# A transformer layer on one core: POOL's additions moved into the block of the exps, norm operations behind an addition, and a tile of sums per group of heads

## The diff under test

Pair 0 of a key tile's exps is added at the end of POOL's work of the exps' own block, and pair 1 at the start of the next block; before, both were added in the next block. The special place of the last split, between the two additions of block 7, goes: it stands behind pair 1 and ahead of pair 0, as in the other blocks. The norm operations of blocks 1 and 5 come behind an addition. The bias is added in block 0 in place of block 1. Each group of heads has its own `tile_sum`, and its first addition waits for the sums of two groups back.

```diff
-LAG_BIAS = 17
+LAG_BIAS = 16
...
-        tile_sum = sb("tile_sum", [P, GH, SEQ])
+        tile_sum = [sb(f"tile_sum{g}", [P, GH, SEQ]) for g in range(NG)]
...
-                            if b := at(s, i, LAG_BIAS - 3):
+                            if b := at(s, i, LAG_BIAS - 2):
                                 load_r(b)
...
-                total = tile_sum[:, heads, :]
+                total = tile_sum[g][:, heads, :]
                 if k == 1:
-                    wait(pool, sum_ready, u)
+                    wait(pool, sum_ready, u - 1)
...
             def blocks(s):
                 for i in range(BLOCKS):
-                    e, ei = at(s, i, LAG_EXP + 1), (i - LAG_EXP - 1) % BLOCKS
-                    adds = e and ei % 4 > 0
                     t = (i - LAG_LO) % BLOCKS
-                    splits = t < HT and (h := at(s, i, LAG_LO))
-                    if adds:
-                        add_tiles(e, ei // 4, ei % 4, 0)
+                    if (i - 1) % 4 > 0 and (b := at(s, i, LAG_EXP + 1)):
+                        add_tiles(b, (i - LAG_EXP - 1) % BLOCKS // 4, (i - 1) % 4, 1)
+                    if i == 0 and (b := at(s, i, LAG_BIAS)):
+                        add_bias(b)
                     if i == 4 and (b := at(s, i, LAG_RESID)):
                         add_residual(b)
-                    if splits and t == HT - 1:
-                        split_hidden(h, t)
-                    if adds:
-                        add_tiles(e, ei // 4, ei % 4, 1)
-                    if splits and t < HT - 1:
-                        split_hidden(h, t)
-                    if i == 1 and (b := at(s, i, LAG_BIAS)):
-                        add_bias(b)
+                    if t < HT and (b := at(s, i, LAG_LO)):
+                        split_hidden(b, t)
+                    if i % 4 > 0 and (b := at(s, i, LAG_EXP)):
+                        add_tiles(b, i // 4, i % 4, 0)
                     if i == 5 and (b := at(s, i, LAG_STAT)):
                         inverse_deviation(b, 0)
                     if i == 1 and (b := at(s, i, LAG_STAT2)):
                         inverse_deviation(b, 1)
...
-                    last = mm(ps_m[BLK * j:BLK * (j + 1), 0, :], sum_into[:], tile_sum[:, j, :], start=True, stop=True)
+                    last = mm(ps_m[BLK * j:BLK * (j + 1), 0, :], sum_into[:], tile_sum[g][:, j, :], start=True, stop=True)
```

## The program it belongs to

```python
x = L0_attn_x                                   # (32, 512, 256)
q, k, v = (lowrank(xh, U, V, b) for each)       # xh: x as (b, s, 8, 32)
scores = einsum('bqhd,bkhd->bhqk', q, k) / DH ** 0.5
out = einsum('bhqk,bkhd->bqhd', softmax(scores), v)
x = layernorm(x + out)
h = silu(x @ (w_gate * SCALE).T) * (x @ (w_up * SCALE).T)
x = layernorm(x + h @ (w_down * SCALE).T)
```

## Baseline

| what | before |
|---|---|
| median of 3 runs | 1776.48 us |
| profiled execution, time / span | 1775.5 us / 1773.7 us |
| PE busy | 1675.9 us (94%) |
| POOL busy | 1397.3 us (79%) |
| DVE busy / ACT busy | 1256.5 us (71%) / 1117.8 us (63%) |
| PE busy in 800 to 1000 us | 196.89 of 200 us |
| POOL busy in 800 to 1000 us | 170.69 of 200 us |
| one addition of exps (L413, L417) | 2.39 us |
| the residual (L429) | 2.39 us |
| one split (L447) | 1.29 us |
| the four norm operations (L433 to L442), first start to last end | 1.67 us |

### Its profile

The page is one execution under the profiler, slowest core; times in us unless marked ns, Lnnn a source line. Parts: engine busy times, 40 slices in busy tenths (PEclk is TensorE's granted clock), DMA queues, the critical chain, the costliest instruction groups (busy, mean ns, idle before and its releaser), DMA issues.

```text
span 1773.7 us, 31624 instructions
## 1 busy us (share of the span) xinstructions
PE 1675.9 (94%) x9512; PEld 1090.9 (62%) x9512; DVE 1256.5 (71%) x2422; ACT 1117.8 (63%) x2122; POOL 1397.3 (79%) x903
## 2 busy tenths in 40 slices
PE   5778999999999999999999999999999999999986
PEld 4434666666666666666666666666666666666654
DVE  4665777777777777777777777777777777777643
ACT  0345676666666666666676666667666666766643
POOL 0256988888898888889888888988888889888883
PEclk9889999999999999999999999999999999999999
DMA  4554455455545544554554455455445545544200
GB/s 109 96 102 96 87 121 94 98 105 110 110 95 116 106 93 97 110 113 96 112 114 88 95 113 112 93 113 120 83 98 118 108 98 104 121 89 96 64 25 24
DMA packets 117116, 174.81 MB, mean 99 GB/s; under 512 B 18240, under 2 KB 54720, under 8 KB 116928
## 3 DMA queue, kind: packets, MB, share of 16 engines
q1 hardware_dynamic: 116928, 172.62, 47.3%
HBM read 53.02 MB, written 16.78 MB: 39 GB/s over the span
## 4 chain that ended last, share of the span: by engine, by line
PE 56%; issue 16%; POOL 12%; ACT 7%; DVE 6%; DMA 1%; SPq 1%; POOLq 0%; DVEq 0%; ACTq 0%
PE ps_f L696 10%; PE ps_st L621 9%; PE ps_f L710 9%; PE ps_s L600 8%; PE ps_pv L636 8%; POOL tile_sum L417 4%; POOL x L429 4%; PE ps_m L647 4%; ACT probs L816 3%; POOL hid_lo L447 3%; PE ps_m L678 2%; DVE row_neg L997 2%; ACT x L835 1%; PE ps_m L667 1%; DVE hid L1054 1%
## 5 line engine op out<-in xcount | busy, mean ns | idle before, releaser
L997 DVE TENSOR_REDUCE row_neg<-ps_s 128x1 f32<-128x512 f32 x1024 | 693.4, 683 | 302.5 <-PE ps_s L600 295.4
L816 ACT ACTIVATE probs<-ps_st 128x512 f32<-128x512 f32 x1024 | 601.1, 599 | 300.5 <-PE ps_st L621 253.6
L417 POOL TENSOR_TENSOR tile_sum<-tile_sum,probs 128x1024 f32<-128x1024 f32 x256 | 608.4, 2394 | 4.6 <-ACT probs L816 4.6
L621 PE MATMUL ps_st<-g_stack,k_stack 100*128 100x512 f32 x1024 | 451.2, 441 | 2.6 <-issue 2.3
L600 PE MATMUL ps_s<-k_stack,g_stack 98*128 98x512 f32 x1024 | 415.7, 407 | 29.0 <-DMA g_stack<-c_rows 12.1
L696 PE MATMUL ps_f<-x_t,gu_hi 128*128 128x512 f32 x1536 | 423.0, 398 | 5.9 <-DVE tanh_g L1044 3.8
L413 POOL TENSOR_TENSOR tile_sum<-probs 128x1024 f32<-128x1024 f32 x128 | 303.9, 2396 | 102.1 <-ACT probs L816 72.3
L696 PEld LDWEIGHTS ps_f<-x_t,gu_hi 128*128 128x128 f32 x1536 | 287.3, 189 | 81.3 <-DVE tanh_g L1044 6.7
L621 PEld LDWEIGHTS ps_st<-g_stack,k_stack 100*128 100x128 f32 x1024 | 194.9, 190 | 193.4 <-issue 137.3
L636 PE MATMUL ps_pv<-probs,x_v 128*32 128x512 f32 x2048 | 277.1, 613 | 0.0
L447 POOL TENSOR_TENSOR hid_lo<-hid,hid_hi 128x512 fp32r<-128x512 f32 x192 | 246.0, 1288 | 23.0 <-ACT hid_hi L857 23.0
(11 more groups left out here) (113 smaller groups left out, 1622.3 us busy)
## 6 DMA issues: line engine op xcount, KB each, us to landing
k_stack<-xt SPq DMA_DIRECT2D x256, 128.0 KB, 2.5
g_stack<-gt_hi SPq DMA_DIRECT2D x128, 256.0 KB
x_a<-in_L_attn_x SPq DMA_DIRECT2D x32, 512.0 KB, 7.7
k_stack<-xt SPq DMA_DIRECT2D x256, 64.0 KB, 2.1
g_stack<-gt_lo SPq DMA_DIRECT2D x64, 256.0 KB
x_v<-in_L_attn_x SPq DMA_DIRECT2D x64, 256.0 KB, 6.1
x_r<-in_L_attn_x SPq DMA_DIRECT2D x32, 512.0 KB, 6.9
out_x<-x SPq DMA_DIRECT2D x32, 512.0 KB, 2.6
```

Source lines behind the costliest of these rows:

```text
L417: nc.gpsimd.tensor_tensor(total, total, probs[:, here % RING, heads, :], ALU.add).then_inc(add_done, 1)
L621: mm(ps_st[:, j % 2, :], k_stack[0:ROWS, slot, k * P:(k + 1) * P], g_stack[0:ROWS, slot, :], start=True, stop=True).then_inc(st_ready, 1)
L816: nc.scalar.activation(probs[:, here % RING, j, :], ps_st[:, j % 2, :], ACT.Exp).then_inc(exp_done, 1)
L997: v.tensor_reduce(row_neg[:, g, j, q:q + 1], ps_s[:, q % 2, :], AX.X, ALU.max, negate=True).then_inc(max_done, 1)
```

## A guess before measuring

TensorE, busy 196 to 197 of every 200 us, was taken to set the pace; 1.2 + 0.5 = 1.7 us per batch, times 32 = 54 us, gave 1831 us, range 1782 to 1855.

## Timing with the edit

The kernel now needs 3.0% more time.

| what | before | after |
|---|---|---|
| median, us | 1776.63 (4 runs) | 1829.13 (4 runs, 1827.36 to 1830.7) |
| ratio | | 1.0298, 95% interval 1.0285 to 1.0312 |
| span of the profiled execution, us | 1773.7 | 1828.9 |
| PE busy in 800 to 1000 us | 196.89 | 192.45 |
| POOL busy in 800 to 1000 us | 170.69 | 161.72 |

The account below looks back on a forecast made before the run.

Parts of the forecast that it names:

- The first term: Last `hid_lo` split, ahead of the down projection's second half: it ends later, so TensorE restarts 1.2 us later per batch.
- Its two end points, 832.8 and 831.5: Forecast end of POOL's chain through the last `hid_lo` split: 832.8 after the change, 831.5 before.
- The second term: Residual addition, blocks 4 to 5: ends at 815.4 instead of 814.3, delaying VectorE and `gt_lo`; 0.5 us per batch taken.
- the halving: At the residual, half of up to 1.0 us was taken, since VectorE has idle time to catch up.
- The way to the other side: POOL's backlog goes, an early residual ends VectorE's 0.81 us wait, TensorE gains 26 us: 1750 us; faster had chance 0.14.
- What was said to cost nothing: Second tile of sums, earlier bias and earlier sums remove only waits TensorE does not show; norm results come just ahead of ScalarE's use.
- The gain of 2 or 3 us in the drain: In the drain, the change may gain 2 or 3 us.

## Afterwards

### Why the prediction was right, with its two terms mis-sized

**The main cause.** POOL works through its queue in order, and two of its results are wanted by engines that have no slack to it: the last `hid_lo` split, for which TensorE waits directly, and the residual, for which it waits through VectorE. The change puts both later. TensorE, which paces the kernel, pays each in every batch: with the split alone put back the kernel took 1797.4 us, 31.7 less than the 1829.1 of the changed kernel; with the residual alone put back 1805.7 us, 23.4 less; with both put back 1774.7 us, which is the time before within 0.2%. The two are the whole of the loss of 52.5 us, and they add up: 31.7 and 23.4 singly, 54.4 together.

**The forecast of direction and sum.** 1831 us was predicted and 1829.1 measured, from two terms of 1.2 and 0.5 us in each of 32 batches. That the sum came so close is luck, since its two errors cancel: measured by the kernels that put one back, the terms are 0.99 and 0.73 us.

**The first term: one more addition ahead of the last split, 1.2 us.** The chain of POOL's work was right. From the end of block 5's cast to the end of the last split the forecast was 15.1 us, and the trace has 15.15 (839.96 to 855.11). The wait of TensorE's weight load grew by 1.2 us a batch as forecast, from 0.23 to 1.43. But putting the split back gives 0.99 us a batch, so the growth of the weight load's wait overstates the time. Before, that load's 0.23 us of waiting held up no matmul in the steady stretch; the matmul's own wait, 34.3 us in 32 batches where it was 2.7, grew by 0.99. The forecast counted the load's restart as TensorE's. Its two end points, 832.8 and 831.5, are also 1.3 apart; in the trace of the kernel before the split ended at 831.62, and 1.2 is counted from there.

**The second term: the residual, up to 1.0 us, of which half was taken.** The step that failed is the halving, with its reason that VectorE has idle time to catch up. VectorE is idle some 30% of the time, but not there: behind the residual stand a maximum and `gt_lo`, and TensorE's weight loads came to wait for both, 0.49 and 0.47 us. Before, VectorE reached `gt_lo` 0.03 us after ScalarE had delivered its other input, so there was nothing to catch up with. The residual came 0.85 us later as seen by VectorE (a wait of 1.66 us, 0.81 before), TensorE's matmuls at that place came 0.77 us later, and 0.73 us a batch came back with the residual put back.

**The way to the other side: an earlier residual ends VectorE's wait and gains 26 us.** The change made the residual later, so that did not happen. But the price was wrong too: in the kernel with both put back VectorE waited 4.1 us in all for the residual, 28.3 before, and the time did not move (ratio 0.9993, interval 0.9984 to 1.0003). With the residual early, VectorE waited 0.73 us for ScalarE at `gt_lo` instead. So the wait before the change was no measure of what ending it gains, while nearly all that was added to it was lost.

**What was said to cost nothing.** The two tiles of sums and the early bias, put alone into the kernel before, gave 1774.5 us, no difference. The norm operations behind an addition show no cost either, since they are still there in the kernel with both put back; in the changed kernel their last result came at 845.28, 5.3 us after block 5's cast as forecast, and ScalarE began to use it at 846.22. The gain of 2 or 3 us in the drain is not shown: with both put back, the rest of the change is in the kernel, and the time does not differ from before clear of the noise.

### What to carry to other kernels

On an engine that works in order, a reordering is priced result by result: for each result that another engine wants, walk from the last point at which the queue truly waited to that result, in the old and in the new order, and count what now stands in between. An unchanged busy time says nothing, and an engine that is 15% idle in the steady stretch, as POOL was before (170.69 us busy of 200), can still be late every time at the two places that matter. Give the results that the pacing engine waits for the earliest place in the queue that their inputs allow, and let sums that are wanted later fill the waits.

### What the runs showed of the hardware

A stall of TensorE can cost more than its own length. With the last split moved behind both additions in the old order, TensorE's matmuls stood idle 1.8 us in each batch at that place, and after 22 of the first 28 such stalls the granted clock fell, in whole stretches to 0.50, which is 1.2 GHz, and came back to 2.4 GHz while TensorE worked on. Those batches took 54.8 to 55.2 us, and the six without it 53.2 to 53.4. The stretch from 816 to 818 us of that kernel (columns: length; busy time and instructions of PE, PEld, DVE, ACT, POOL; granted clock, DMA share, GB/s), and two neighbouring matmuls in it:

```profile
816.00:818.00 2.00, 2.00 (x12) 2.00 (x11) 0.00 (x0) 0.00 (x0) 2.00 (x2) 0.50 0.00 0
```

```profile
816.08 0.41 PE L708 MATMUL ps_f<-wd_hi,hid_hi 128*128 128x256 f32 x1
816.29 0.41 PE L708 MATMUL ps_f<-wd_hi,hid_lo 128*128 128x256 f32 x1
...
870.40 0.28 PE L708 MATMUL ps_f<-wd_hi,hid_hi 128*128 128x256 f32 x1
870.52 0.28 PE L708 MATMUL ps_f<-wd_hi,hid_lo 128*128 128x256 f32 x1
```

Matmuls of 256 columns follow each other after 0.21 us there, and after 0.12 us one batch later at full clock. The changed kernel, whose matmuls stand idle 1.0 us at the same place, kept a granted clock of 1.00 in the 2 us behind each of its first 29 such waits.

The Trainium skill, in "TensorE: Matmul & The Clock Gate", section "Wait — 56ns, not 53.3ns?", puts the start-to-start time of back-to-back matmuls at the number of columns over 1.2 GHz while the clock is low, and over 2.4 GHz plus about 2.5 ns when it is high; for 256 columns that would be, as an estimate, 213 and 109 ns. This case's trace agrees with 0.21 us at the low clock; at the high one its 0.12 us is a little more, with a weight load of its own beside each matmul.
